# A new order for the parts of a two-layer delta-rule and expert kernel

## The diff under test

In the preparation, the weights are turned ahead of batch 0's key units, and the square root of batch 1's head norms (`head_std(1)`) goes behind those units on ScalarE. Batch 0's `r` units move ahead of the early rounds, and batch 1's `p` units into them. Half of the folds of the first expert weight come before the first key products on GpSimd, the rest two to a diagonal. The residual's load waits for the turned weights, as before. Its statistics go ahead of the drain of batch 1's solved triangles. In the expert stages, a new part `scale` lets ScalarE multiply gathered rows by their weights in place; `add` then is two additions of 128x512 on VectorE. `PLAN` and `STAGE_SLOT` are laid out anew: the last stage begins at slot 94 instead of 101.

```diff
-        UNIT_ORDER = (("v", 0), ("k", 0), ("p", 0), ("t", 0), ("r", 0), ("v", 1), ("r", 1), ("k", 1), ("p", 1), ("t", 1))
-        BESIDE_EARLY = [(kind, b, q) for kind, b in (("r", 0), ("v", 1), ("r", 1), ("k", 1)) for q in range(4)]
+        UNIT_ORDER = (("v", 0), ("k", 0), ("r", 0), ("p", 0), ("t", 0), ("v", 1), ("r", 1), ("k", 1), ("p", 1), ("t", 1))
+        BESIDE_EARLY = [(kind, b, q) for kind, b in (("v", 1), ("r", 1), ("k", 1), ("p", 1)) for q in range(4)]
...
-            83: [("scatter", (3, 0))],
...
-            97: [("scatter", (3, 7))],
...
-            131: [("rotor_turn", 5), ("scatter", (4, 0))],
...
-            148: [("scatter", (4, 7)), ("rotor_stat", 7)],
...
+            80: [("rotor_rows", 2), ("scatter", (3, 0))],
...
+            89: [("scatter", (3, 7))],
...
+            118: [("scatter", (4, 0))],
...
+            135: [("route_ht", 13), ("scatter", (4, 7))],
...
-        STAGE_SLOT = (0, 12, 28, 51, 77, 89, 101)
+        STAGE_SLOT = (0, 13, 29, 47, 70, 82, 94)
...
             for b in range(B):
+                if b == 0:
+                    for part in range(1, C // 2 + 1):
+                        fold_row(part)
                 pool.wait_ge(sem("keys"), b + 1)
...
-                    else:
-                        fold_row(delta)
+                    elif delta <= C // 2:
+                        fold_row(C // 2 + delta)
...
             make_beta(1)
             act.wait_ge(sem("decays"), 1)
-            head_std(1)
             evacuate_units("v", 0)
             evacuate_v(1)
             turn_beta(1)
+            evacuate_weights(range(n_w2 + n_w1))
             copy_keys(0)
             evacuate_units("k", 0)
-            evacuate_weights(range(0, n_w2))
-            evacuate_units("p", 0, 0, 1)
-            evacuate_weights(range(n_w2, n_w2 + n_w1))
-            evacuate_units("p", 0, 2, 3)
+            head_std(1)
+            evacuate_units("r", 0)
+            evacuate_units("p", 0)
             for r in EARLY_ROUNDS:
                 early_round(r)
-                if r == 8:
+                if r == 7:
                     copy_keys(1)
...
-            evacuate_units("p", 1)
...
+                    if part == "scale":
+                        s = stage_of_group(i)
+                        act.wait_ge(sem("weights"), s + 1)
+                        act.wait_ge(sem(f"gathered{i % 2}"), 16 * TOPK * GT * (i // 2 + 1))
+                        for k in range(TOPK):
+                            for q in range(GT):
+                                at = group_place(i) + q - stage_tiles(s)[0]
+                                ins = act.activation(yg[i % 2][:, k, q, :], yg[i % 2][:, k, q, :], ACT.Copy, scale=wsel[s][:, k, at:at + 1])
+                        ins.then_inc(sem("scaled"), 1)
...
-            turn_units("k", 0)
             pe.wait_ge(sem("w2_loaded"), 16)
             turn_weights(range(0, n_w2))
-            turn_units("p", 0, 0, 1)
             pe.wait_ge(sem("w1_folded"), 1)
             turn_weights(range(n_w2, n_w2 + n_w1))
-            turn_units("p", 0, 2, 3)
+            turn_units("k", 0)
+            turn_units("r", 0)
+            turn_units("p", 0)
             turn_units("t", 0)
...
-            turn_units("p", 1)
             turn_units("t", 1)
...
             solve(1)
-            evacuate_solved(1)
-
             dve.wait_ge(sem("xres_loaded"), 16)
             dve.wait_ge(sem("chunk_shift"), B)
             for tile in range(TILES):
                 ins = dve.bn_stats(stat[:, tile, :], xres[:, tile, :])
             link(ins)
             variance(TILES, res_shift[:, :], var[:, :], "ln_var")
+            evacuate_solved(1)
...
                     if part == "add":
-                        s = stage_of_group(i)
-                        dve.wait_ge(sem(f"gathered{i % 2}"), 16 * TOPK * GT * (i // 2 + 1))
+                        dve.wait_ge(sem("scaled"), i + 1)
                         for k in range(TOPK):
-                            for q in range(GT):
-                                at = group_place(i) + q - stage_tiles(s)[0]
-                                ins = dve.scalar_tensor_tensor(out=xres[:, tile + q, :], in0=yg[i % 2][:, k, q, :], scalar=wsel[s][:, k, at:at + 1],
-                                                               in1=xres[:, tile + q, :], op0=ALU.mult, op1=ALU.add)
+                            ins = dve.tensor_tensor(here, here, yg[i % 2][:, k, :, :].rearrange("p q d -> p (q d)"), ALU.add)
```

More of the change, by code:

```diff
@@ L496, in build @@
[L496 to L527, removed]
-            131: [("rotor_turn", 5), ("scatter", (4, 0))],
-            132: [("rotor_ht", 5), ("place_rest", 4)],
-            133: [("rotor_value", 5), ("scatter", (4, 1)), ("add", 6)],
-            135: [("rotor_mul", 5), ("scatter", (4, 2))],
@@ L532, in build @@
-            136: [("rotor_sum", 5)],
-            137: [("scatter", (4, 3))],
-            139: [("rotor_back", 5), ("scatter", (4, 4))],
-            140: [("add", 7)],
-            141: [("rotor_out", 5)],
-            142: [("rotor_add", 5), ("scatter", (4, 5))],
-            143: [("route_stat", 13)],
-            144: [("route_power", 13), ("route_shift", 13)],
-            145: [("route_rows", 13), ("scatter", (4, 6)), ("rotor_stat", 6)],
-            146: [("rotor_power", 6), ("rotor_shift", 6)],
@@ L542, in build @@
-            147: [("route_turn", 13), ("rotor_rows", 6)],
-            148: [("scatter", (4, 7)), ("rotor_stat", 7)],
-            149: [("route_ht", 13)],
-            150: [("route_gates", 13), ("rotor_power", 7), ("rotor_shift", 7)],
-            151: [("route_keep", 13), ("rotor_turn", 6), ("choose_first", 5)],
-            152: [("rotor_ht", 6), ("rotor_rows", 7), ("gather", (8, 0))],
-            153: [("rotor_value", 6), ("choose_second", 5)],
-            154: [("odds", 5), ("rank", 5)],
@@ L550, in build @@
-            155: [("place_rows", 5), ("gather", (8, 1))],
-            156: [("rotor_turn", 7), ("scatter", (5, 0))],
-            157: [("rotor_ht", 7), ("rotor_mul", 6), ("scatter", (5, 1))],
-            158: [("rotor_sum", 6), ("rotor_value", 7)],
-            159: [("scatter", (5, 2))],
-            160: [("scatter", (5, 3))],
-            161: [("rotor_back", 6), ("scatter", (5, 4))],
-            163: [("rotor_mul", 7), ("rotor_out", 6), ("scatter", (5, 5))],
-            164: [("rotor_add", 6), ("scatter", (5, 6))],
@@ L559, in build @@
-            165: [("rotor_sum", 7), ("scatter", (5, 7))],
-            167: [("rotor_back", 7), ("gather", (8, 2))],
-            168: [("gather", (8, 3))],
-            169: [("rotor_out", 7), ("route_stat", 14), ("gather", (9, 0))],
-            170: [("route_power", 14), ("route_shift", 14), ("rotor_add", 7)],
-            171: [("route_rows", 14), ("gather", (9, 1))],
-            172: [("route_stat", 15), ("gather", (9, 2))],
-            173: [("route_power", 15), ("route_shift", 15), ("route_turn", 14)],
@@ L567, in build @@
-            174: [("route_ht", 14), ("route_rows", 15), ("place_rest", 5), ("gather", (9, 3))],
-            175: [("route_gates", 14)],
-            176: [("route_keep", 14), ("route_turn", 15), ("add", 8)],
-            177: [("route_ht", 15)],
-            178: [("route_gates", 15), ("add", 9)],
-            179: [("route_keep", 15)],
-            180: [("choose_first", 6)],
-            182: [("choose_second", 6)],
-            183: [("odds", 6), ("rank", 6)],
-            184: [("place_rows", 6), ("gather", (10, 0))],
@@ L577, in build @@
-            185: [("scatter", (6, 0))],
-            186: [("place_rest", 6), ("scatter", (6, 1))],
-            188: [("scatter", (6, 2))],
-            189: [("scatter", (6, 3))],
-            190: [("scatter", (6, 4))],
-            192: [("scatter", (6, 5))],
-            193: [("scatter", (6, 6))],
-            194: [("scatter", (6, 7))],
-            196: [("gather", (10, 1))],
-            197: [("gather", (10, 2))],
-            198: [("gather", (10, 3))],
-            200: [("add", 10), ("gather", (11, 0))],
@@ L589, in build @@
-            201: [("gather", (11, 1))],
-            202: [("gather", (11, 2))],
-            204: [("gather", (11, 3))],
-            206: [("add", 11)],
-            208: [("gather", (12, 0))],
-            209: [("gather", (12, 1))],
-            210: [("gather", (12, 2))],
-            212: [("gather", (12, 3))],
-            213: [("gather", (13, 0))],
-            214: [("add", 12), ("gather", (13, 1))],
-            216: [("gather", (13, 2))],
-            217: [("gather", (13, 3))],
-            219: [("add", 13)],
@@ L602, in build @@
-            232: [("gather", (14, 0))],
-            234: [("gather", (14, 1))],
-            236: [("gather", (14, 2))],
-            238: [("gather", (14, 3))],
-            240: [("add", 14), ("gather", (15, 0))],
-            243: [("gather", (15, 1))],
-            245: [("gather", (15, 2))],
-            247: [("gather", (15, 3))],
-            249: [("add", 15)],
```

(209 more changed lines are left out.)

## The program it belongs to

```python
def layernorm(x): return (x - mean(x)) / sqrt(var(x) + 1e-5)
def attn_a(out, W_write, W_read, W_beta, decay):     # out: (2, 2048, 128), 8 heads of 16
    rk = heads(out) / max(norm(heads(out)), 1e-12);  wk = rk shifted by one row
    v = heads(out @ W_write.T) * beta;  beta = sigmoid(out @ W_beta.T)
    # chunked delta rule: A = inverse of a unit lower triangle of decayed key products,
    # v = A @ v, wk_cum = A @ (wk * beta * decay); a scan over chunks carries the state S
    return out + o @ W_read.T
def attn_b(x, Wk, Wv, Wo, freqs):
    rotors = exp(1j * t * freqs)
    return real(cumsum(x @ Wv.T * rotors, axis=1) * conj(rotors)) @ Wo.T
def ffn(x, gate_w, w1, b1, w2, b2):                   # 8 experts, the best 2 of each row
    weights, sel = top_k(x @ gate_w, 2);  weights = softmax(weights)
    y = [swiglu(x @ w1[e].T + b1[e]) @ w2[e].T + b2[e] for e in range(8)]
    return sum over the 2 chosen of y[sel] * weights
x = x + attn_a(layernorm(x));  x = x + ffn(layernorm(x))
x = x + attn_b(layernorm(x));  x = x + ffn(layernorm(x))
```

## Baseline

| what | value |
|---|---|
| median of 3 runs | 862.98 us (860.92 to 865.35) |
| profiled execution | 864.8 us, span 863.1 us |
| TensorE busy (matmul) | 627.8 us, 73% |
| VectorE busy | 568.1 us, 66% |
| ScalarE busy | 406.5 us, 47% |
| GpSimd busy | 462.7 us, 54% |
| mean granted TensorE clock | 0.782 |
| chain that ended last | PE 31%, POOL 25%, DVE 21%, issue 15%, DMA 5%, ACT 3% |
| scatters (128) / gathers (128) on GpSimd | 131.4 us / 128.1 us |
| add of gathered rows on VectorE (128 of 128x128) | 36.5 us, 347 ns each |

### One profiled run, no edit

One profiled execution on the slowest core, in us unless ns is written; L12 is line 12 of the kernel. 1 busy time (PEld: TensorE's weight loads), 2 busy tenths in 40 slices (PEclk: granted clock), 3 DMA queues, 4 the chain that ended last, 5 costly groups with the idle time before them and its releaser, 6 DMA issues.

```text
span 863.1 us, 28058 instructions
## 1 busy us (share of the span) xinstructions
PE 627.8 (73%) x11001; PEld 535.7 (62%) x11001; DVE 568.1 (66%) x1592; ACT 406.5 (47%) x969; POOL 462.7 (54%) x475
## 2 busy tenths in 40 slices
PE   0764557767777878777999699966983697998940
PEld 0763446656666767656888578854772476877830
DVE  4899997353333565756676488875977595955722
ACT  3829446842323332534656355633551445554520
POOL 3499084127423266446757607667356576276624
PEclk9775756655676666757999799995995699998985
DMA  6244300000000000011334324322221232334512
GB/s 203 61 146 122 98 3 4 5 3 4 5 5 4 5 5 10 23 63 43 105 101 137 81 70 110 97 69 80 80 63 49 62 108 78 107 117 124 137 55 61
DMA packets 81809, 58.35 MB, mean 68 GB/s; under 512 B 9996, under 2 KB 76306, under 8 KB 81428
## 3 DMA queue, kind: packets, MB, share of 16 engines
q1 hardware_dynamic: 69652, 36.35, 14.8%
q0 software_dynamic: 8192, 16.79, 6.4%
q10 hardware_dynamic: 3840, 3.42, 1.3%
HBM read 28.22 MB, written 28.31 MB: 65 GB/s over the span
## 4 chain that ended last, share of the span: by engine, by line
PE 31%; POOL 25%; DVE 21%; issue 15%; DMA 5%; ACT 3%; POOLq 0%; SPq 0%; DVEq 0%; ACTq 0%
POOL xs L843 12%; PE quad L1245 11%; POOL yg L913 8%; PE bank L1245 4%; PE quad L1514 3%; DMA xc<-in_L_attn_a_out_dram 2%; DVE att L1668 2%; PE bank L1440 2%; PE quad L1488 2%; DVE xres L1978 2%; DVE sq L1667 2%; PE bank L1329 2%; POOL products L783 2%; PE quad L1490 2%; PE quad L1489 2%
## 5 line engine op out<-in xcount | busy, mean ns | idle before, releaser
L913 POOL DMA_INDIRECT yg<-yd,idx x128 | 128.1, 1001 | 91.9 <-DMA yd<-ysb 39.8
L843 POOL DMA_INDIRECT xs<-hrow,idx x128 | 131.4, 1027 | 39.1 <-issue 35.9
L1211 ACT ACTIVATE gs<-quad 128x256 f32<-128x256 f32 x184 | 70.2, 384 | 87.4 <-PE quad L1490 87.3
L1488 PE MATMUL quad<-w_hi,hi 128*128 x184 | 84.4, 459 | 36.6 <-DVE vact L2030 28.2
L1514 PE MATMUL quad<-w2t,hmt 128*128 x736 | 110.1, 286 | 0.6 <-ACT ysb L1224 0.6
L1514 PEld LDWEIGHTS quad<-w2t,hmt 128*128 128x128 f32 x736 | 99.3, 196 | 0.9 <-issue 0.8
L1900 DVE STREAM_TRANSPOSE state<-quad 128x64 f32<-128x64 f32 x128 | 31.9, 249 | 92.9 <-PE quad L1245 92.0
L2030 DVE TENSOR_SCALAR vact<-quad 128x256 f32<-128x256 f32 x184 | 72.7, 419 | 24.1 <-ACT gs L1211 23.1
L1245 PE MATMUL quad<-step,state 32*32 32x48 f32 x2048 | 66.8, 254 | 14.3 <-issue 9.5
L1490 PE MATMUL quad<-w_hi,lo 128*128 x184 | 75.7, 412 | 0.0
L1489 PE MATMUL quad<-w_lo,hi 128*128 x184 | 75.2, 408 | 0.0
(11 more groups left out here) (273 smaller groups left out, 1535.0 us busy)
## 6 DMA issues: line engine op xcount, KB each, us to landing
xb<-xs SPq DMA_DIRECT2D x92, 128.0 KB
yd<-ysb SPq DMA_DIRECT2D x92, 128.0 KB, 1.9
xs<-zeros SPq DMA_DIRECT2D x11, 512.0 KB, 3.6
xc<-in_L_attn_a_out_dram SPq DMA_DIRECT2D x2, 1024.0 KB
w1n<-in_L_ffn_dense_w_dram ACTq DMA_DIRECT2D x1, 2048.0 KB, 13.5
xs<-hrow,idx POOLq DMA_INDIRECT x128
yg<-yd,idx POOLq DMA_INDIRECT x128
out_dram<-xres SPq DMA_DIRECT2D x8, 256.0 KB, 2.7
```

The source lines that it names most:

```text
L843: pool.indirect_dma_start(xs[ROWS_AT[s]], bass.IndirectOffsetOnAxis(idx[s][:, k, t:t + 1], 0), hrow[:, tile + t, :], None).then_inc(sem(f" ...
L913: pool.indirect_dma_start(yg[c % 2][:, k, q, :], None, yd[ROWS_AT[s]][0:2 * stage_pairs(s) * P, :], bass.IndirectOffsetOnAxis(idx[s][:, k, ...
L1211: act.activation(gs[n % 2][:, k, :], bank[2 + k][:, 0:F], ACT.Gelu_apprx_sigmoid).then_inc(sem("gelu"), 1)
L1488: pe.matmul(bank[2 + k][:, :], hi[n % 2][:, k, :], high, start=True, stop=False)
```

## On the chip

The edit cost 0.62% of the run time.

The changed kernel takes 869.8 us (median of four, 868.74 to 871.91), the kernel before 862.05 us beside it. The ratio of the two is 1.0062, with a 95% interval of 1.0033 to 1.0091; the quotient of the medians alone is 1.0090, at that interval's upper end. The profiled execution has a span of 867.9 us (863.1 before) and a mean granted clock of 0.793 (0.782).

The account below looks back on a forecast made before the run. The preparation before the scan and the expert stages with their empty slots were taken to bound the changing part. Stages 22 us less, preparation 1 more: 842 us, range 826 to 860; chance of faster 0.82.

Parts of the forecast that it names:

- The late square root, 12 to 17 us: Preparation on ScalarE: batch 1's root behind the key units comes 12 to 17 us later, and VectorE's first solve with it.
- Thirteen us gained behind the early rounds, so a preparation at about plus 1: Tail before the scan: attention units 5 us, statistics 6.12, variance about 2 gained; against 12 to 17 lost, about +1 us.
- Two gaps between stages, 12 and 8 us: Expert stages: earlier scatters gain 12 us in the stretch at 564 to 600 us and 8 at 645 to 680.
- The sums that leave VectorE, worth 2 at most: Expert stages: moving work of the gathered-row sums from VectorE to ScalarE gains 2 us at most.
- The way to the other side, 875 us: Slower case: root costs 17 us or more, tail returns half, ScalarE waits, gaps stay; about 875 us; chance of slower 0.10.

## Review

### Why the prediction was wrong

The forecast was 842 us, faster; the kernel took 869.8 us against 862.05, a ratio of 1.0062. **The cause is two costs that together outweigh a real gain: the new preparation alone makes the kernel 1.07% slower, and scaling gathered rows on ScalarE costs 0.59 to 0.98%, while the new order of the expert stages alone gains 0.99%.** With the old preparation the changed kernel stands at 0.996 of the kernel before, with the multiply-adds back on VectorE at 0.9964; either undone alone makes it faster than before. These add up: 1.07 for the preparation less 0.40 for the new expert stages with the scaling is 0.67%. Of the 28 us between forecast and measurement, some 8 lie in the preparation (9.2 lost, 1 forecast), 11.5 in the order of the stages (8.5 gained, 20 forecast) and 7 to 10 in the scaling (5 to 8 lost, 2 gained in the forecast).

- *The late square root, 12 to 17 us.* Right in mechanism, and near in size by luck. ScalarE works through its list in order and got the weights, the key copy and the key units ahead of the root. The root itself came 23.6 us later (64.60 to 88.18), since little more than 4 of the idle 9.26 us were won back: ScalarE now waited 4.91 us for TensorE's value units instead. VectorE felt less of it, because before it had come to the root's result 9.7 us after that was there (64.92 and 74.59), a slack that the prediction did not count. The reciprocal that opens VectorE's solve moved by 13.9 us, 74.6 to 88.5: 10.95 of waiting for the root, and 2.9 because the first batch's diagonals ended later. The prediction put those 2.9 us at nothing: GpSimd folds expert weights for 8.8 us ahead of its first key products, and VectorE waited 4.68 us for these instead of 1.86. Putting the root alone back took the kernel from 1.0062 to 1.0014 and the scan's start halfway back, from 208.0 to 202.8 us (197.9 before). In that trace the rest lies in the diagonals and in the `r` units, 5.3 us on ScalarE ahead of the solved units; folds and `r` units were not tried alone.
- *Thirteen us gained behind the early rounds, so a preparation at about plus 1.* This step failed. Eight of the 13 were the residual's 32 statistics and their variance. They were on the chain of waits, yet moving them away gained next to nothing: from the last drain of the solved units to the scan's first state transpose it took 11.2 us with them in between and 11.0 without. TensorE's first products of the scan fill most of that time anyway; it had waited 2.21 us for the statistics to end, and without them it pauses for 1.69 us, the cause of which stays open. The other five, the attention units in the early rounds, came about as forecast: from the first batch's first solved drain to the second's it took 81.8 to 83.7 us in the three traces with the old preparation and 76.6 to 78.2 in the four with the whole new one, 5.2 less on average (3.5 in the pair before and after). So 14 us lost stood against 5 gained: the scan started 10.2 us later, and the preparation alone cost 9.2 us (1.0107).
- *Two gaps between stages, 12 and 8 us.* Half right. The new order alone gained 8.5 us, not 20. In its trace the first gap shrank by 11.3 us (25.4 to 14.1) and the second by 5.3 (41.2 to 35.9), but gaps are not gains: the wait ahead of the second stage, which the prediction left out, grew by 9.2 us (2.6 to 11.8). The second layer's first pair came 9.6 us sooner, and 2.1 us of that were a scan that ended sooner in that execution. In the chain that ended last, the way there goes through gathers, rotor part, routing and scatters, with expert pairs between them; the first gather started 19.8 us sooner, and about half of that arrived.
- *The sums that leave VectorE, worth 2 at most.* Wrong in sign. They were counted as load, and as load they fit: VectorE's time for them fell from 36.5 to 22.1 us. But eight products on ScalarE take 2.43 us and the two additions 1.42, where eight multiply-adds on VectorE took 2.30, so each group has a longer chain; and they stand in ScalarE's list ahead of what each pair of blocks needs. The last stage takes 44.4 us with them and 41.0 with the multiply-adds back on VectorE (44.2 and 42.1 with the old preparation), and ScalarE stands still for gathers for 24.9 us. The Trainium skill, page "ScalarE: Activation LUTs", section "What ACT_TABLE_LOAD costs", gives 186 ns and 0.833 ns per element, 93 ns for a pointer operand, and an overlap of 93 ns back to back; for 128 elements that is an estimate of 386 ns each and 2.44 us for eight, and the trace agrees (387 ns, 2.43 us).
- *The way to the other side, 875 us.* It came closer than the forecast. It named the root at its full cost, the tail behind the early rounds giving back half, ScalarE waiting inside the pipeline and gaps that keep their length. The tail gave back some 5 of 13 us and ScalarE did hold up the pipeline, but both gaps became shorter. It was weighed too lightly: the eight us of statistics in the 13 that balanced the root rested on no row that showed what would wait next.

### What to carry to other kernels

Work that stands on the chain of waits is worth its length only if nothing else is waiting for the same event; look for what would end last with it gone, as here the scan's first products. In the same way, look at how long a result lies unused before its reader comes: here 9.7 of the root's 23.6 us were free. Moving a small part behind a batch on an engine that works in order costs whatever the batch holds beyond that slack, for everybody who needs that part, so one square root of 0.32 us held up the solve by 11 us. And an engine that is busy 47% of the time is not free: ask what stands behind the moved work in its queue, and whether the chain has become longer.

### What was not expected of the hardware

The scan has the same instructions in both kernels, yet its stretch was shorter after the change, and TensorE's mean granted clock, as a share of full speed, was higher there: 0.70 against 0.66, both between the two levels, 1.2 and 2.4 GHz (stretches of the scan before and after; busy time of each engine, clock, DMA):

```profile
198.00:372.00 174.00, 136.81 (x5685) 118.01 (x5675) 83.42 (x340) 56.05 (x142) 82.88 (x86) 0.66 0.03 8
```

```profile
208.00:377.00 169.00, 132.65 (x5691) 114.67 (x5683) 83.12 (x337) 55.99 (x141) 82.56 (x85) 0.70 0.03 8
```

TensorE is busy 4.2 us less for the same products. So in this pair of traces the scan gave back 4.6 of the 10.2 us that it started late (the first expert pair comes at 397.3 against 391.7 us). The change is not shown to be the reason. From first state to first pair it took 193.9 us before and 189.3 after; over all traces it was 190.7 to 195.7 in the three traces with the old preparation and 189.3 to 192.9 in the five with the new one, with or without the root put back. Nor does the granted clock of that stretch order them: 191.4 us at 0.69 and 191.7 at 0.62 are two of these five. Why one execution of the scan takes longer than another stays open. One pair of traces therefore put the preparation's cost at 5.6 us, where the timed runs say 9.2.
